# The first tap of a short convolution, moved from VectorE to ScalarE in a fused decoder layer

## The chip, the cores and the metric

The kernel runs on one core of a Trainium2 chip. The metric is the device time of one execution in microseconds (us); less is better. Engine names in the profile: PE is TensorE (PEld its weight loads), DVE is VectorE, ACT is ScalarE, POOL is GpSimd, SP is SyncE.

## The reference

One decoder layer over `x` of shape (16, 256, 128): a Mamba mixer, a cross-attention to 1024 shared context keys with 8 heads, and a mixture of 8 experts, each followed by a residual and a layer norm. The change touches the mixer's depthwise convolution of four taps:

```
proj = hidden_states @ in_proj_w.T
hs, gate = (proj[..., :I], proj[..., I:])                 # I = 256 channels
x = lax.conv_general_dilated(x, conv_w, (1,), [(1, 2)], feature_group_count=I, ...)   # 4 taps
x = x + conv_b[None, :, None]
u = silu(x)
...                                                       # x_proj, three rmsnorms, softplus
h = dA_t * h + dBu_t                                      # scan over 256 steps, 16 states
y = (einsum(h_seq, Cm) + u * D) * silu(gate);  out = y @ out_proj_w.T
...
sim = q k^T; softmax over 1024 keys; attn @ v; Wout       # 8 heads
...
h = x w1; relu^2; w2; weights of the top 2 experts
```

## The kernel before, in words

The kernel is written engine by engine: each engine has its own program, its instructions run in the order in which they are written, and they wait for one another by semaphores. All programs share one loop, `run_pipeline`, over `i` from -3 to 17. In iteration `i` the stages of five sequences of the batch are worked on at once: `jn = i + 3` (input projection), `jf = i + 2` (convolution, gate, projections), `js = i + 1` (the scan over its 16 states), the attention heads of sequence `i` and `i + 1`, `jx = i - 1` and `jo = i - 2` (experts, output). An iteration has eight slots `h`, one attention head each; a list in each engine's program says in which order the slot's pieces come.

The convolution of a sequence is prepared at the end of slot 7: TensorE writes the input projection into the shared PSUM bank `mf` (L658), ScalarE copies it to `hs` in SBUF (`copy_input`, L1100, 128 x 512). In slot 0 of the next iteration VectorE makes the convolution (`convolve_01`, `convolve_23`): channels are two tiles `ct` of 128 rows, so tap 0 with the bias is two `tensor_scalar` instructions (L1399) and the taps 1 to 3 are six `scalar_tensor_tensor` (L1403), 128 x 256 each, all into `vz`. ScalarE takes the logarithm-and-exponent steps of silu from `vz` in slot 1 (`conv_terms`, L1046), and GpSimd multiplies to `u` in slot 2.

Around this runs the attention. A head's scores are made on TensorE in four chunks (`scores`, L416 to L418: three matmuls with 512 columns each), alternately into the two PSUM banks `st0` and `st1`. ScalarE exponentiates each chunk into `p_t` (`exp_scores`, L839) and TensorE multiplies `p_t` by the context (`weigh`, L426, into `gb`). As there are two banks, a chunk may only be written when the exponential of the chunk two before it is done:

```
if due(past := CH * g + c - 1):
    pe.wait_ge(p_ready, past)
```

So chunk 1 of the head that begins in slot 0 waits for the exponential of chunk 3 of the head before, `exp_3`, which is the last piece of ScalarE's slot 7 and stands right behind `copy_input`. In slot 0 TensorE's order is `scores_0`, `weigh_before_2`, `query` (L498 to L500, new queries into `qz`), `scores_1`, `row_scores_0` (L438, into `sm`), and so on. ScalarE's slot 0 begins with `exp_0` and `high_query` (L924, the upper half of the query, which `row_scores_0` waits for). VectorE takes row maxima of `sm` in every slot (`row_max`, L1361), and `low_query` (L1440) is the first piece of its slot 1. In slot 3 ScalarE has `copy_weighed` (L966), `normalise_x2` (L859), `exp_2`, `inverse_rms` (L1011) in a row, and TensorE's `transpose_x2` (L582) waits for the bank that L1011 empties.

The iterations -3 to -1 fill the pipeline: TensorE has little to do there, and VectorE runs the scan of the first sequence. L606 is the output projection of the mixer, which waits for VectorE's `y` (L1477).

Of the kernel before, what the change touches and what calls it, by code (L numbers as in the profile page):

```python
# [7 lines left out]
ALU = mybir.AluOpType  # L8
ACT = mybir.ActivationFunctionType
AX = mybir.AxisListType  # L10

B, L, H = 16, 256, 128
I = 256
CT = I // 128
# [3 lines left out]
K = 4  # L18
# [24 lines left out]
def valid(j):  # L43

    return not isinstance(j, int) or 0 <= j < B


def valid_head(g):
    return not isinstance(g, int) or 0 <= g < B * HEADS


def due(count):

    return not isinstance(count, int) or count > 0
# [17 lines left out]
def use(kind, j):  # L72

    return USES[kind, j] + 1
# [31 lines left out]
def decoder(nc, d, out):  # L106
    with ExitStack() as ctx:
# [6 lines left out]
        def sem(name):  # L114
            return ctx.enter_context(nc.semaphore(name))
# [14 lines left out]
        conv_w, conv_b, dt_b = chan[:, :, 0:K], chan[:, :, K], chan[:, :, K + 1]  # L130
# [29 lines left out]
        hs = sb("hs", [128, CT, L + K - 1])  # L160
        vz = sb("vz", [128, 2 * CT, L])
# [93 lines left out]
        mf_full = sem("mf_full")  # L255
        mf_drained = sem("mf_drained")
        conv_done = sem("conv_done")
        sg_a_ready = sem("sg_a_ready")
        sg_e_ready = sem("sg_e_ready")
        sg_l_ready = sem("sg_l_ready")  # L260
# [7 lines left out]
        u_ready = sem("u_ready")  # L268
# [542 lines left out]
        def _(act):  # L811
            fn = nc.scalar.activation
# [84 lines left out]
            def iteration(i):  # L897
                jn, jf, js, jx, jo = i + 3, i + 2, i + 1, i - 1, i - 2
                for h in range(HEADS):
# [140 lines left out]

                    def conv_terms():
                        if valid(jf) and h == 1:
                            act.wait_ge(conv_done, 2 * K * (jf + 1))
                            if due(past := jf):
                                act.wait_ge(u_ready, past)
                            fn(sg[:, :, :], vz[:, 0:CT, :], ACT.Abs).then_inc(sg_a_ready, 1)  # L1046
                            act.wait_ge(sg_a_ready, jf + 1)
                            fn(sg[:, :, :], sg[:, :, :], ACT.Exp, scale=-1.0).then_inc(sg_e_ready, 1)
                            act.wait_ge(sg_e_ready, jf + 1)
                            fn(sg[:, :, :], sg[:, :, :], ACT.Ln, bias=1.0).then_inc(sg_l_ready, 1)  # L1050
# [10 lines left out]
                    def exp_3():  # L1061
                        if valid_head(g):
                            exp_scores(g, hd, 3)
# [30 lines left out]

                    def copy_input():
                        if valid(jn) and h == 7:
                            if due(past := 2 * K * jn):
                                act.wait_ge(conv_done, past)
                            act.wait_ge(mf_full, use("hs", jn))
                            fn(hs[:, :, 1:1 + L], mf[:, :].rearrange("p (c t) -> p c t", c=CT), ACT.Copy).then_inc(mf_drained, 1)  # L1100

                    if h == 0:
                        exp_0()
                        high_query()
                        decay_a()
                        exp_1()
                        copy_gate()
                        exp_2()
                        decay_b()
                        exp_3()  # L1110
                        max_row()
                        decay_c()
                    elif h == 1:
                        exp_0()
                        high_query()
                        decay_a()
                        positive()
                        square()
                        exp_1()
                        copy_weighed()  # L1120
                        exp_2()
                        decay_b()
                        conv_terms()
                        max_row()
                        decay_c()
                        exp_3()
                    elif h == 2:
                        sigmoid_of_conv()
                        exp_0()
                        high_query()  # L1130
                        inverse_std_2()
                        decay_a()
                        exp_1()
                        exp_2()
                        decay_b()
                        exp_3()
                        max_row()
                        channel_squares()
                        decay_c()
                        normalise_out()  # L1140
                        inverse_std_1()
                    elif h == 3:
                        exp_0()
                        high_query()
                        decay_a()
                        exp_1()
                        copy_weighed()
                        normalise_x2()
                        exp_2()
                        inverse_rms()  # L1150
                        high_x2()
                        decay_b()
                        max_row()
                        decay_c()
                        router_exp()
                        exp_3()
                    elif h == 4:
                        exp_0()
                        high_query()
                        decay_a()  # L1160
                        step_bias()
                        exp_1()
                        layers_of_last()
                        positive_and_square()
                        softplus_terms()
                        exp_2()
                        decay_b()
                        exp_3()
                        max_row()
                        decay_c()  # L1170
                    elif h == 5:
                        exp_0()
                        high_query()
                        positive()
                        decay_a()
                        square()
                        exp_1()
                        copy_weighed()
                        exp_2()
                        decay_b()  # L1180
                        max_row()
                        decay_c()
                        exp_3()
                    elif h == 6:
                        exp_0()
                        high_query()
                        positive()
                        decay_a()
                        square()
                        exp_1()  # L1190
                        gate_terms()
                        exp_2()
                        decay_b()
                        inverse_std_0()
                        exp_3()
                        max_row()
                        decay_c()
                        normalise_x1()
                    elif h == 7:
                        exp_0()  # L1200
                        high_x1()
                        high_query()
                        exp_1()
                        copy_weighed()
                        decay_a_and_skip()
                        exp_2()
                        decay_b()
                        max_row()
                        sigmoid_of_gate()
                        decay_c()  # L1210
                        copy_input()
                        exp_3()

            run_pipeline(iteration, fold)
# [83 lines left out]
        def _(dve):  # L1298
            v = nc.vector
# [91 lines left out]
            def convolve(jf, taps):  # L1391

                dve.wait_ge(mf_drained, use("hs", jf))
                if due(past := jf):
                    dve.wait_ge(u_ready, past)
                for k in taps:
                    for ct in range(CT):
                        if k == 0:
                            v.tensor_scalar(vz[:, ct, :], hs[:, ct, 0:L], conv_w[:, ct, 0:1], conv_b[:, ct:ct + 1],  # L1399
                                            ALU.mult, ALU.add).then_inc(conv_done, 1)  # L1400
                        else:
                            dve.wait_ge(conv_done, 2 * K * jf + CT * (k - 1) + ct + 1)
                            v.scalar_tensor_tensor(vz[:, ct, :], hs[:, ct, k:k + L], conv_w[:, ct, k:k + 1], vz[:, ct, :],  # L1403
                                                   ALU.mult, ALU.add).then_inc(conv_done, 1)

            def iteration(i):
                jf, js, jx, jo = i + 2, i + 1, i - 1, i - 2
                for h in range(HEADS):
# [103 lines left out]

                    def convolve_01():
                        if valid(jf) and h == 0:
                            convolve(jf, (0, 1))

                    def add_heads():
                        if valid_head(g - 2):
# [237 lines left out]
```

## Time and profile before

| | |
|---|---|
| median of 3 runs | 1432.12 us (1431.32 to 1434.19) |
| the profiled execution | 1433.71 us |
| its span, first to last instruction | 1431.9 us |
| TensorE busy | 1304.9 us, 91% |
| VectorE busy | 1236.2 us, 86% |
| ScalarE busy | 931.5 us, 65% |
| GpSimd busy | 859.6 us, 60% |

The profiled execution is 1.8 us longer than its span. Busy shares are averages over stages with different limits; which wait ends last at a place is read from the timeline there.

### The profile page before, as it was taken

The numbers are of one execution on the slowest core, as the hardware profiler recorded it, in microseconds if no ns is written. First come the engines' busy times: TensorE is split into PE (matmuls) and PEld (weight loads), VectorE is DVE, ScalarE is ACT, GpSimd is POOL, SyncE is SP. The second block draws the span as 40 slices with busy tenths as digits, with TensorE's granted clock in tenths as the row PEclk, the third lists the DMA queues.
The fourth block names the chain that finished last, engine by engine and source line by source line (L and its number), as shares of the span: only waits on it lengthen the run. The fifth ranks groups of instructions, "written<-read, shape, count | busy, mean of one in ns | idle before, by whom it ended". The sixth has DMA issues, their size and how long they took to land. (4 is left out here: it accounts for less than half of the span.)

```text
span 1431.9 us, 19664 instructions
## 1 busy us (share of the span) xinstructions
PE 1304.9 (91%) x5696; PEld 856.2 (60%) x5696; DVE 1236.2 (86%) x2308; ACT 931.5 (65%) x2074; POOL 859.6 (60%) x621
## 2 busy tenths in 40 slices
PE   4128999999999999999999999999999999999995
PEld 3015566666666666666666666666666666666664
DVE  3988889898999989898999989899999989887543
ACT  4435666776767676776767677676767677664443
POOL 2876766667656666666656666766666666761000
PEclk9556999999999999999999999999999999999998
DMA  7030302121020302121030302121030302100000
GB/s 238 23 122 4 122 5 92 36 90 42 27 99 4 123 8 90 41 90 37 10 121 5 122 9 89 41 78 49 5 126 5 114 14 89 38 4 1 5 0 8
DMA packets 33931, 79.75 MB, mean 56 GB/s; under 512 B 4864, under 2 KB 16448, under 8 KB 33824
## 3 DMA queue, kind: packets, MB, share of 16 engines
q1 hardware_dynamic: 33376, 78.29, 16.4%
q8 instruction: 47, 0.77, 0.2%
q14 instruction: 60, 0.49, 0.1%
q10 hardware_dynamic: 448, 0.20, 0.1%
HBM read 75.86 MB, written 2.62 MB: 55 GB/s over the span
## 5 line engine op out<-in xcount | busy, mean ns | idle before, releaser
L1234 POOL TENSOR_TENSOR hc<-hst,c_all 128x512 f32<-128x512 f32 x248 | 326.3, 1316 | 377.7 <-DVE hst L1335 377.7
L426 PE MATMUL gb<-p_t,ctx 128*97 128x512 f32 x1024 | 527.9, 597 | 5.4 <-ACT g_t L966 5.4
L1227 POOL TENSOR_TENSOR db<-dtu,b_all 128x512 f32<-128x512 f32 x256 | 410.5, 1607 | 1.3
L1361 DVE TENSOR_REDUCE mx<-sm 128x1 fp32r<-128x1024 f32 x256 | 311.7, 1218 | 88.9 <-PE sm L438 87.5
L839 ACT ACTIVATE p_t<-st 128x512 f32<-128x512 f32 x512 | 296.1, 591 | 132.8 <-PE st L418 129.5
L1335 DVE TENSOR_TENSOR_SCAN hst<-da,db 128x512 f32<-128x512 f32 x256 | 336.3, 1313 | 5.3 <-POOL db L1227 4.2
L416 PE MATMUL st<-q_hi,key_hi 97*128 97x512 f32 x512 | 286.5, 560 | 3.7 <-ACT p_t L839 3.0
L847 ACT ACTIVATE da<-dt,a_neg 128x255 f32<-128x255 f32 x512 | 229.4, 499 | 12.7 <-POOL dt L1269 11.5
L417 PE MATMUL st<-q_lo,key_hi 97*128 97x512 f32 x512 | 203.6, 398 | 0.0
L418 PE MATMUL st<-q_hi,key_lo 97*128 97x512 f32 x512 | 202.4, 395 | 0.0
L438 PE MATMUL sm<-key_hi,q_hi 96*128 96x512 f32 x512 | 189.2, 451 | 7.1 <-DVE mx L1361 3.6
L426 PEld LDWEIGHTS gb<-p_t,ctx 128*97 128x97 f32 x1024 | 156.0, 164 | 54.6 <-ACT p_t L839 12.4
L1346 DVE TENSOR_TENSOR ysum<-ysum,hc 128x512 f32<-128x512 f32 x256 | 172.1, 672 | 0.1
L1059 ACT ACTIVATE q_hi<-sm 1x256 fp32r<-1x256 f32 x128 | 48.2, 377 | 141.4 <-PE sm L670 140.6
L416 PEld LDWEIGHTS st<-q_hi,key_hi 97*128 97x128 f32 x512 | 97.5, 190 | 61.0 <-issue 42.5
L438 PEld LDWEIGHTS sm<-key_hi,q_hi 96*128 96x128 f32 x512 | 84.7, 191 | 73.2 <-issue 43.7
L417 PEld LDWEIGHTS st<-q_lo,key_hi 97*128 97x128 f32 x512 | 98.3, 192 | 38.4 <-issue 35.8
L620 PEld LDWEIGHTS qz<-wvo,g_t 97*128 97x128 f32 x512 | 75.9, 190 | 58.1 <-issue 56.5
L418 PEld LDWEIGHTS st<-q_hi,key_lo 97*128 97x128 f32 x512 | 96.7, 189 | 22.2
L498 PE MATMUL qz<-x_hi,wqk_hi 128*96 128x256 f32 x128 | 81.3, 635 | 4.5 <-DVE x_lo L1426 4.5
L1529 DVE SCALAR_TENSOR_TENSOR acc<-qz,rden,acc 128x128 f32<-128x128 f32 x256 | 78.0, 347 | 4.9 <-DVE rden L1522 0.4
L620 PE MATMUL qz<-wvo,g_t 97*128 97x129 f32 x512 | 78.2, 275 | 0.8 <-ACT g_t L966 0.7
(156 smaller groups left out, 1782.6 us busy)
## 6 DMA issues: line engine op xcount, KB each, us to landing
b_all<-bc_rows SPq DMA_DIRECT2D x64, 512.0 KB, 6.5
c_all<-bc_rows SPq DMA_DIRECT2D x64, 512.0 KB, 7.3
x_t<-in_x_t SPq DMA_DIRECT2D x16, 128.0 KB, 2.0
x_tok<-in_x SPq DMA_DIRECT2D x16, 128.0 KB, 2.2
out<-out_tok SPq DMA_DIRECT2D x16, 128.0 KB, 4.8
w<-in_w SPq DMA_DIRECT2D x2, 512.0 KB, 7.1
p_t<-in_wq_t SPq DMA_DIRECT2D x1, 512.0 KB, 6.0
p_t<-in_wo SPq DMA_DIRECT2D x1, 512.0 KB, 7.6
```

The costliest lines, as they stand in the source:

```text
L416: mm(st[c % 2][:, :], key_hi[:, ks], hi, start=True, stop=False)
L417: mm(st[c % 2][:, :], key_hi[:, ks], lo, start=False, stop=False)
L418: mm(st[c % 2][:, :], key_lo[:, ks], hi, start=False, stop=True).then_inc(st_full, 1)
L426: m = mm(gb[0:CD + 1, :], ctx_1[:, kt, :], p_t[:, kt, :, :].rearrange("p a q -> p (a q)"), start=kt == 0, stop=kt == KT - 1)
L438: m = mm(sm[:, 512 * k:512 * k + 512], q_hi[0:CD, (h // 2) % 2, h % 2, 128 * qt:128 * qt + 128], key_hi[0:CD, 512 * k:512 * k + 512], star ...
L839: fn(p_t[:, CH * (h % 2) + c, :, :], st[c % 2][:, :].rearrange("p (a q) -> p a q", a=2), ACT.Exp).then_inc(p_ready, 1)
L847: m = fn(da[:, n % RING, ct, 1:L], dt[:, ct, 1:L], ACT.Exp, scale=a_neg[:, ct, n:n + 1])
L1227: tt(db[:, n % RING], dtu[:, :, :], b_all[:, n:n + 1, :].to_broadcast([128, CT, L]), ALU.mult).then_inc(db_ready, 1)
L1234: tt(hc[:, n % RING], hst[:, n % RING], c_all[:, n:n + 1, :].to_broadcast([128, CT, L]), ALU.mult).then_inc(hc_ready, 1)
L1335: v.tensor_tensor_scan(rows, decays, drives, 0.0, ALU.mult, ALU.add).then_inc(scan_done, 1)
L1346: v.tensor_tensor(ysum[:, :, :], ysum[:, :, :], hc[:, n % RING], ALU.add).then_inc(ysum_done, 1)
L1361: v.tensor_reduce(mx[:, qt, CD:CD + 1], sm[:, :], AX.X, ALU.max).then_inc(max_ready, 1)
```

## The change

ScalarE makes tap 0 with the bias, as two activations with a per-row scale and a per-row bias, right behind its copy of the input projection and ahead of `exp_3`. They wait for the copy to be complete (ScalarE's own semaphore) and for `u` of the sequence before, the last reader of `vz`. VectorE's tap 1 waits for them through a new semaphore; VectorE counts 6 instructions for each convolution in `conv_done` where it counted 8.

```
                     def copy_input():
                         if valid(jn) and h == 7:
-                            if due(past := 2 * K * jn):
+                            if due(past := 2 * (K - 1) * jn):
                                 act.wait_ge(conv_done, past)
...
+                    def first_tap():
+                        if valid(jn):
+                            act.wait_ge(mf_drained, use("hs", jn))
+                            if due(past := jn):
+                                act.wait_ge(u_ready, past)
+                            for ct in range(CT):
+                                fn(vz[:, ct, :], hs[:, ct, 0:L], ACT.Identity, bias=conv_b[:, ct:ct + 1], scale=conv_w[:, ct, 0:1]) \
+                                    .then_inc(first_tap_done, 1)
...
                         copy_input()
+                        first_tap()
                         exp_3()
...
-                        if k == 0:
-                            v.tensor_scalar(vz[:, ct, :], hs[:, ct, 0:L], conv_w[:, ct, 0:1], conv_b[:, ct:ct + 1],
-                                            ALU.mult, ALU.add).then_inc(conv_done, 1)
+                        if k == 1:
+                            dve.wait_ge(first_tap_done, CT * jf + ct + 1)
                         else:
-                            dve.wait_ge(conv_done, 2 * K * jf + CT * (k - 1) + ct + 1)
-                            v.scalar_tensor_tensor(vz[:, ct, :], hs[:, ct, k:k + L], conv_w[:, ct, k:k + 1], vz[:, ct, :],
-                                                   ALU.mult, ALU.add).then_inc(conv_done, 1)
+                            dve.wait_ge(conv_done, 2 * (K - 1) * jf + CT * (k - 2) + ct + 1)
+                        v.scalar_tensor_tensor(vz[:, ct, :], hs[:, ct, k:k + L], conv_w[:, ct, k:k + 1], vz[:, ct, :],
+                                               ALU.mult, ALU.add).then_inc(conv_done, 1)
...
-                            convolve(jf, (0, 1))
+                            convolve(jf, (1,))
```

ScalarE at the turn from slot 7 of one iteration to slot 0 of the next, in the middle of the program, before (`da` is the decay of the scan, and the two `p_t` in one row are `exp_3` of the old head and `exp_0` of the new one):

```order
940 L847 ACTIVATE da<-dt,a_neg 128x255 [waits scan_done,dt_ready]
941 L847 ACTIVATE da<-dt,a_neg 128x255
942 L1100 ACTIVATE hs<-mf 128x2x256 [waits mf_full,conv_done]
943 L839 ACTIVATE p_t<-st 128x512 [waits st_full] x2
944 L924 ACTIVATE q_hi<-qz 96x256 [waits q_full]
945 L847 ACTIVATE da<-dt,a_neg 128x255 [waits scan_done,dt_ready]
946 L847 ACTIVATE da<-dt,a_neg 128x255
```

The same place of ScalarE now (line numbers are one higher):

```order
958 L848 ACTIVATE da<-dt,a_neg 128x255 [waits scan_done,dt_ready]
959 L848 ACTIVATE da<-dt,a_neg 128x255
960 L1101 ACTIVATE hs<-mf 128x2x256 [waits mf_full,conv_done]
961 L1109 ACTIVATE vz<-hs,chan 128x256 [waits u_ready,mf_drained]
962 L1109 ACTIVATE vz<-hs,chan 128x256
963 L840 ACTIVATE p_t<-st 128x512 [waits st_full] x2
964 L925 ACTIVATE q_hi<-qz 96x256 [waits q_full]
965 L848 ACTIVATE da<-dt,a_neg 128x255 [waits scan_done,dt_ready]
966 L848 ACTIVATE da<-dt,a_neg 128x255
```

The two new activations stand between the copy to `hs` and the two exponentials; nothing else moved on ScalarE.

VectorE at the convolution in slot 0 of the same iteration, before, from the division of the old head (`rden`, `acc`) to the first row maximum of slot 1:

```order
853 L1522 RECIPROCAL rden<-qz 128x2 [waits z_full]
854 L1529 SCALAR_TENSOR_TENSOR acc<-qz,rden,acc 128x128 [waits acc_added,rden_ready]
855 L1529 SCALAR_TENSOR_TENSOR acc<-qz,rden,acc 128x128
856 L1399 TENSOR_SCALAR vz<-hs,chan 128x256 [waits u_ready,mf_drained]
857 L1399 TENSOR_SCALAR vz<-hs,chan 128x256
858 L1403 SCALAR_TENSOR_TENSOR vz<-hs,chan,vz 128x256 [waits conv_done] x2
859 L1403 SCALAR_TENSOR_TENSOR vz<-hs,chan,vz 128x256 [waits conv_done,u_ready,mf_drained]
860 L1403 SCALAR_TENSOR_TENSOR vz<-hs,chan,vz 128x256 [waits conv_done] x3
861 L1440 TENSOR_TENSOR q_lo<-qz,q_hi 96x256 [waits q_hi_ready]
862 L1361 TENSOR_REDUCE mx<-sm 128x1 [waits row_full,sm_full]
```

The same place of VectorE now:

```order
845 L1532 RECIPROCAL rden<-qz 128x2 [waits z_full]
846 L1539 SCALAR_TENSOR_TENSOR acc<-qz,rden,acc 128x128 [waits acc_added,rden_ready]
847 L1539 SCALAR_TENSOR_TENSOR acc<-qz,rden,acc 128x128
848 L1413 SCALAR_TENSOR_TENSOR vz<-hs,chan,vz 128x256 [waits first_tap_done,u_ready,mf_drained]
849 L1413 SCALAR_TENSOR_TENSOR vz<-hs,chan,vz 128x256 [waits first_tap_done]
850 L1413 SCALAR_TENSOR_TENSOR vz<-hs,chan,vz 128x256 [waits conv_done,u_ready,mf_drained]
851 L1413 SCALAR_TENSOR_TENSOR vz<-hs,chan,vz 128x256 [waits conv_done] x3
852 L1450 TENSOR_TENSOR q_lo<-qz,q_hi 96x256 [waits q_hi_ready]
853 L1372 TENSOR_REDUCE mx<-sm 128x1 [waits row_full,sm_full]
```

The two `tensor_scalar` are gone and the first two of the six others wait for ScalarE. TensorE's order is the same, row by row.

## Rows read from the trace of the kernel before

**Rows 1.** Page, part 1: busy us (share of the span) xinstructions.
```profile
PE 1304.9 (91%) x5696; PEld 856.2 (60%) x5696; DVE 1236.2 (86%) x2308; ACT 931.5 (65%) x2074; POOL 859.6 (60%) x621
```

**Rows 2.** Waits of TensorE: line, releaser, us in total, times, longest us.
```profile
PE mf L606 <- DVE y L1477: 15.9, 1, 15.9
...
PE mf L582 <- ACT x L859: 4.9, 3, 4.5
...
PE st L416 <- ACT p_t L839: 3.0, 13, 0.2
```

**Rows 3.** Timeline, slot 7 to slot 0: start us, us, work, [idle before <-releaser].
```profile
676.11 0.60 ACT L1100 ACTIVATE hs<-mf 128x512 f32<-128x512 f32 x1
...
676.60 1.08 ACT L839 ACTIVATE p_t<-st 128x512 f32<-128x512 f32 x2
...
677.25 0.50 PE L416 MATMUL st<-q_hi,key_hi 97*128 97x512 f32 x1 [0.23 <-ACT p_t L839]
```

**Rows 4.** Timeline of ScalarE, slots 2 and 3 of the same iteration.
```profile
703.19 0.38 ACT L1092 ACTIVATE xd_sq<-mf 96x256 f32<-96x256 f32 x1
703.47 0.37 ACT L1093 ACTIVATE xd<-mf 96x256 f32<-96x256 f32 x1
...
708.25 0.60 ACT L966 ACTIVATE g_t<-gb 97x512 f32<-97x512 f32 x1 [0.41 <-PE gb L426]
708.75 0.87 ACT L859 ACTIVATE x<-acc,shift,rstd 128x128 f32<-128x128 f32 x2
709.52 0.58 ACT L839 ACTIVATE p_t<-st 128x512 f32<-128x512 f32 x1
```

**Rows 5.** Group of line L1048: busy us, mean ns of one | idle before us.
```profile
L1048 ACT ACTIVATE sg<-sg 128x512 f32<-128x512 f32 x16 | 10.1, 630 | 0.5
```

**Rows 6.** Timeline of VectorE, slots 0 and 1.
```profile
683.81 1.67 DVE L1399 TENSOR_SCALAR vz<-hs,chan 128x256 f32<-128x256 f32 x2
685.39 2.45 DVE L1403 SCALAR_TENSOR_TENSOR vz<-hs,chan,vz 128x256 f32<-128x256 f32 x6
...
688.49 1.23 DVE L1361 TENSOR_REDUCE mx<-sm 128x1 fp32r<-128x1024 f32 x1 [0.31 <-PE sm L438]
```

**Rows 7.** Timeline of GpSimd beside the same taps.
```profile
683.73 1.27 POOL L1227 TENSOR_TENSOR db<-dtu,b_all 128x512 f32<-128x512 f32 x1
```

**Rows 8.** Line L1399 alone: duration ns min/median/max.
```profile
L1399 DVE TENSOR_SCALAR vz<-hs,chan x32: 401/817/1357, 9.0 to 1172.0; 128x256 f32<-128x256 f32 x32
```

**Rows 9.** Timeline of TensorE in slot 3.
```profile
710.51 0.41 PE L582 MATMUL mf<-ident,x 128*128 128x128 f32 x2 [0.90 <-ACT rms L1011]
```

**Rows 10.** Stretches: us, busy us of PE PEld DVE ACT POOL, PEclk, DMA.
```profile
708.00:714.00 6.00, 5.10 (x26) 3.26 (x24) 5.74 (x9) 4.39 (x12) 5.08 (x5) 1.00 0.03 8
1400.00:1432.00 32.00, 17.42 (x93) 13.91 (x91) 13.68 (x60) 11.91 (x27) 0.73 (x1) 0.79 0.03 9
```

**Rows 11.** Timeline of the filling, iteration -1: VectorE.
```profile
51.87 2.25 DVE L1399 TENSOR_SCALAR vz<-hs,chan 128x256 f32<-128x256 f32 x2
```

**Rows 12.** Stretch of the filling, columns as in rows 10.
```profile
54.00:94.60 40.60, 5.23 (x10) 2.51 (x10) 39.70 (x42) 14.72 (x32) 30.86 (x17) 0.50 0.31 98
```

**Rows 13.** Timeline of iteration 0: ScalarE.
```profile
110.95 0.60 ACT L1100 ACTIVATE hs<-mf 128x512 f32<-128x512 f32 x1
111.44 0.37 ACT L924 ACTIVATE q_hi<-qz 96x256 fp32r<-96x256 f32 x1
```

**Rows 14.** Timeline of iteration 0: TensorE.
```profile
111.87 1.22 PE L438 MATMUL sm<-key_hi,q_hi 96*128 96x512 f32 x2 [2.11 <-ACT q_hi L924]
...
126.11 1.19 PE L438 MATMUL sm<-key_hi,q_hi 96*128 96x512 f32 x2 [1.66 <-DVE mx L1361]
```

**Rows 15.** Timeline of iteration 0: VectorE.
```profile
118.15 1.93 DVE L1399 TENSOR_SCALAR vz<-hs,chan 128x256 f32<-128x256 f32 x2
120.00 4.50 DVE L1403 SCALAR_TENSOR_TENSOR vz<-hs,chan,vz 128x256 f32<-128x256 f32 x6
```

More of the change, by code:

```diff
@@ L257, in decoder @@
         conv_done = sem("conv_done")
+        first_tap_done = sem("first_tap_done")
         sg_a_ready = sem("sg_a_ready")
@@ L1042, in conv_terms @@
                         if valid(jf) and h == 1:
-                            act.wait_ge(conv_done, 2 * K * (jf + 1))
+                            act.wait_ge(conv_done, 2 * (K - 1) * (jf + 1))
                             if due(past := jf):
```

## The prediction

> **What bounds the kernel now.** I read the engines' shares first, then TensorE's own waits, then the timeline around the place of the change. TensorE is busy 91% of the span, VectorE 86%, ScalarE 65% [rows 1]. The table of TensorE's waits is short: what is not one long wait of the filling or of the end (as the 15.9 us for `y`) is a few tenths of a us, repeated in each iteration [rows 2]. So in the middle of the program TensorE is the bound, and a repeated wait costs what it lasts. One of these repeated waits is the one to look at: L416 waits 13 times for ScalarE's `p_t`, 3.0 us in all, 0.2 us at the longest [rows 2]. Thirteen is the number of iterations in which a head ends in slot 7, another begins in slot 0, and an input projection is copied between (`i` from 0 to 12).
>
> The timeline shows this wait in one iteration. The copy to `hs` begins at 676.11 on ScalarE, the exponential `exp_3` follows it at 676.60, and L416 at 677.25 is `scores_1` of the new head: it needs the bank that `exp_3` reads, and TensorE has sat idle for 0.23 us [rows 3]. So `exp_3` is already the last thing for which TensorE waits here. There is no slack: each us by which `exp_3` comes later is a us of TensorE.
>
> **What is added on ScalarE.** The two new activations stand ahead of `exp_3`. Their price, from rows of similar work: a copy of 512 columns lets the next instruction begin after 0.49 us (676.11 to 676.60) [rows 3], one of 256 columns after 0.28 (703.19 to 703.47) [rows 4], so 128 columns are worth 0.105. The nearest operation is L859, an Identity with per-row scale and per-row bias, of 128 columns: two of them from 708.75 until the next instruction at 709.52, 0.385 each [rows 4]. With 128 columns more, one first tap takes 0.385 + 0.105 = 0.49 us from its start to the next one's.
>
> They also wait for the copy's end, where `exp_3` began while the copy was still draining. The same kind of wait, on ScalarE's own last result, is L1048's: 0.5 us of idle time over 16 times, 0.03 each [rows 5]. So tap 0 begins 0.60 + 0.03 = 0.63 us after the copy's start, and `exp_3` 0.63 + 2 x 0.49 = 1.61 after it, in place of 0.49: **1.12 us later**. Bounds: if 256 columns cost no more than 128, 0.63 + 0.77 - 0.49 = 0.91; if the activations don't overlap, each takes some 0.59 (the copy lasts 0.60 where it hands on after 0.49), and it is 0.63 + 1.18 - 0.49 = 1.32. I take the middle one, which is put together from like operations. The other wait of the tap, for `u` of the sequence before, was met in slot 2, five slots earlier, and costs nothing.
>
> Behind the waiting tap stand `exp_3`, `exp_0`, `high_query` and the next decay; all move by the same 1.12 us, and TensorE's `row_scores_0`, which waits for `high_query`, moves with TensorE itself. So it is one delay, not two. 13 x 1.12 = **+14.6 us** (11.8 to 17.2).
>
> **Does the iteration give it back?** What could is a later wait of TensorE whose releaser does not move with TensorE. The largest is L582 in slot 3: 0.90 us [rows 9]. Its releaser L1011 stands in an unbroken row of ScalarE's work that begins at 708.25, with `copy_weighed`, and that one was waiting for TensorE's own L426 [rows 4]. So the wait moves along with TensorE and stays. I take nothing back.
>
> **What is removed from VectorE.** In the middle of the program the two taps take 1.67 us in slot 0 [rows 6]; one alone lasts from 401 to 1357 ns, median 817 [rows 8]. The long ones end with a GpSimd instruction: the taps begin at 683.81, GpSimd's L1227 runs from 683.73 to 685.00 [rows 7], and the first tap ends at about 685.1 (the pair's end less the unblocked 0.40 of the second). So 0.80 of the 1.67 us is the taps' own work and the rest is a wait for GpSimd, which the next VectorE instruction with operands in SBUF may inherit. Either way nothing comes of it here: one instruction behind the convolution VectorE waits 0.31 us for TensorE, at the row maximum at 688.49 [rows 6]. The relief makes this wait longer by 0.8 to 1.67 us, and nobody waits for VectorE in between: `low_query` alone stands there, and TensorE needs its result only behind the row scores of slot 1, which need that row maximum first. If that cover were gone, it would be worth up to 13 x 1.67 = 21.7 us.
>
> The Trainium skill (SBUF — State Buffer, "SBUF: two separate sides") says that VectorE and GpSimd share a port pair under an exclusive lock that is held for a whole instruction; the times of rows 6 and 7 agree. By it the blocked 0.87 us would pass to the next instruction and the sum would be as below; with the taps' whole time taken as saved, the filling (next part) would give back 1.4 us more, +12.0 in place of +13.4.
>
> A rule of the skill speaks against the change: ScalarE: Activation LUTs, "Rules for kernel authors", says to put multiplications and additions on VectorE. The rows go the other way in engine time (median 0.82 us on VectorE, blocked, against an estimated 0.59 on ScalarE) and would make it 2 x 13 x 0.23 = 6 us saved; an unblocked 0.40 would make it 5 us lost. Neither is the sum, as the taps are paid for by the engine that waits.
>
> **The filling.** In iteration -1 VectorE sets the pace: busy 39.70 of 40.60 us behind the convolution [rows 12], and TensorE waits for `y` at its end [rows 2]. The taps took 2.25 us there [rows 11], and ScalarE, with 14.72 us of work in that stretch, can take them. I count the unblocked 0.8 us as gained (0 if GpSimd holds VectorE up anyway, 2.25 if nothing is inherited). In iteration 0 the taps delay `high_query`, which follows the copy at once (111.44) [rows 13], and TensorE's L438 waits 2.11 us for it [rows 14]: +1.12. But then VectorE's convolution, 1.93 and 4.50 us because GpSimd holds up about half of it [rows 15], is what TensorE waits for, 1.66 us at 126.11 [rows 14]. The delay falls into the blocked time, and behind the last block stands one instruction of 0.40 fewer: -0.4 instead of +1.12 (bounds -0.8, both taps' own work and the delay hidden, and +1.12). For the very first sequence the new taps lie on ScalarE between copy and convolution in place of VectorE's, 0 within a tenth.
>
> **The sum.** 14.6 - 0.8 - 0.4 = **+13.4 us**. The profiled execution (span 1431.9, itself 1433.7) would come to a span of 1445.3; it lies 1.6 us above the median of its three runs, within their spread, so the prediction goes from the median: 1432.1 + 13.4 = **1445.5 us**. Bounds: 11.8 - 2.25 - 0.8 = +8.8 and 17.2 + 1.1 = +18.3, 1440.9 to 1450.4.
>
> **The rivals.**
> - *Given back at L582.* If the wait of 0.90 us is not tied to TensorE, it absorbs that much of each delay: 13 x (1.12 - 0.90) - 1.2 = +1.7, 1433.8 us, no change. Against it: `copy_weighed` waited for TensorE [rows 4]. It holds as soon as that wait of 0.41 us belongs to something else. Chance 0.06.
> - *VectorE is what TensorE follows, and it becomes faster.* VectorE is busy 86%. If ScalarE's delay were covered and slot 1 began with TensorE waiting for VectorE, 13 x 0.8 + 1.2 = 11.6 us would be gained: 1420.5. For it: iteration 0 is like that [rows 14]. Against it: in the steady iterations VectorE is the one that waits, 0.31 us [rows 6]; the point from which it decides is where this wait is zero. Chance 0.03.
> - *The clock falls.* The stall becomes 0.23 + 1.12 = 1.35 us of idle TensorE. Behind the 0.90 us of slot 3 the granted clock stays 1.00, that is 2.4 GHz [rows 9, 10]; in the last 32 us, with an idle time of 4.5 us [rows 2], it is 0.79 on average, so some 13.4 us lie at 1.2 GHz [rows 10]. If half of that, 6.7 us, followed each stall, it would cost 3.4 us each time, 13 x 3.4 = 44 more: 1489. 1.35 lies nearer to the 0.90 that did nothing. Chance 0.04.
>
> **How the numbers follow.** The forecast has 0.83, and 0.04 is left for what I don't see. The predicted time is the forecast's. The bounds of its terms make the range 1440 to 1450.5, which holds its 0.83 nearly whole; the rivals lie outside. About 0.2%, 2.9 us, is what a measurement of this kernel can tell from no change. Slower by more: forecast, clock and most of the rest, 0.91; within it: the first rival, 0.06; faster: 0.03.
>
> **What would show it.** Right, if L416 waits 13 times some 1.35 us for `p_t` (17 to 18 us in all); if the new activations last some 0.59 us and begin 0.63 after the copy's start; if the iterations are 1.1 us longer, judged by the copies' starts; if L582 still waits 0.90; if VectorE's wait at the first row maximum of slot 1 grows. Wrong, if L416's wait grows less than `exp_3` moves, if L582's wait shrinks, or if the clock row leaves 1.00 in the middle.

## The result, and the profile after

The changed kernel takes 1446.55 us (median of 4 runs, 1445.80 to 1446.58), the kernel before beside it 1432.58 (1431.32 to 1434.19): ratio 1.0096, 95% interval 1.0078 to 1.0113, slower by 14.0 us. The profiled execution of the changed kernel is its fastest run, 1445.80 us with a span of 1444.0, 12.1 us over the span of before.

TensorE's waits in the changed kernel (line, releaser, us in total, times, longest us; lines of this kernel are one higher than before in most places):

```profile
PE st L417 <- ACT p_t L840: 17.7, 14, 1.4
...
PE mf L583 <- ACT rms L1012: 11.7, 13, 0.9
```

The wait for `p_t` was 3.0 us in 13 times [rows 2] and is 17.7: 14.7 us more, the size of the whole difference. The wait for `y` at the end of the filling is 15.9 us as before, and L583, which is L582 of before, still waits 0.9 us each time. In iteration 0 the row scores L439 wait 3.30 us for the query, 2.11 before [rows 14]: there the step shows at the row scores too. The place, in one iteration in the middle:

```profile
681.30 0.60 ACT L1101 ACTIVATE hs<-mf 128x512 f32<-128x512 f32 x1
681.93 1.09 ACT L1109 ACTIVATE vz<-hs,chan 128x256 f32<-128x256 f32 x2
682.93 1.06 ACT L840 ACTIVATE p_t<-st 128x512 f32<-128x512 f32 x2
683.55 0.50 PE L417 MATMUL st<-q_hi,key_hi 97*128 97x512 f32 x1 [1.35 <-ACT p_t L840]
```

The copy begins at 681.30, the taps 0.63 later, `exp_3` 1.63 later where it was 0.49 [rows 3]; TensorE's wait is 1.35 in place of 0.23. Set side by side, instruction by instruction, TensorE's matmuls fall 1.118 us further behind those of before at L417, and this distance then stays within 0.04 us until the same place of the next iteration, where another such step comes. The next copy follows after 82.23 us; before it was 81.15.

The taps alone (min/median/max ns), and VectorE in slots 0 and 1 of that iteration:

```profile
L1109 ACT ACTIVATE vz<-hs,chan x32: 585/593/601, 8.8 to 1175.8; 128x256 f32<-128x256 f32 x32
```
```profile
690.10 2.50 DVE L1413 SCALAR_TENSOR_TENSOR vz<-hs,chan,vz 128x256 f32<-128x256 f32 x6
692.96 0.42 DVE L1450 TENSOR_TENSOR q_lo<-qz,q_hi 96x256 fp32r<-96x256 f32 x1 [0.36 <-ACT q_hi L925]
694.78 1.23 DVE L1372 TENSOR_REDUCE mx<-sm 128x1 fp32r<-128x1024 f32 x1 [1.40 <-PE sm L439]
```

VectorE's relief turns into waiting here: 0.31 us up to this row maximum before [rows 6], 0.36 + 1.40 now, for TensorE and for ScalarE's half of the query. The two taps had taken 1.67 us [rows 6].

### The profile page after: what moved, and what is told of

The parts are those of the page before. It is cut to its first block and busy times, and to the rows that moved or that the text cites. A ratio compares the mean times of both kernels' runs of the same rounds, so it can differ in the third digit from the quotient of the medians.

```text
span 1444.0 us, 19679 instructions
## 1 busy us (share of the span) xinstructions
PE 1302.4 (90%) x5696; PEld 855.2 (59%) x5696; DVE 1215.3 (84%) x2276; ACT 950.9 (66%) x2106; POOL 842.9 (58%) x621
## 5 line engine op out<-in xcount | busy, mean ns | idle before, releaser
L1238 POOL TENSOR_TENSOR db<-dtu,b_all 128x512 f32<-128x512 f32 x256 | 394.7, 1545 | 1.3
L417 PE MATMUL st<-q_hi,key_hi 97*128 97x512 f32 x512 | 286.4, 559 | 18.2 <-ACT p_t L840 17.7
L848 ACT ACTIVATE da<-dt,a_neg 128x255 f32<-128x255 f32 x512 | 229.2, 499 | 12.8 <-POOL dt L1280 11.5
L439 PE MATMUL sm<-key_hi,q_hi 96*128 96x512 f32 x512 | 188.9, 450 | 6.5 <-ACT q_hi L925 4.5
L417 PEld LDWEIGHTS st<-q_hi,key_hi 97*128 97x128 f32 x512 | 97.5, 190 | 75.6 <-issue 42.5
L439 PEld LDWEIGHTS sm<-key_hi,q_hi 96*128 96x128 f32 x512 | 84.7, 191 | 72.4 <-issue 41.9
```

Of the source, the lines that this page charges most:

```text
L417: mm(st[c % 2][:, :], key_hi[:, ks], hi, start=True, stop=False)
L439: m = mm(sm[:, 512 * k:512 * k + 512], q_hi[0:CD, (h // 2) % 2, h % 2, 128 * qt:128 * qt + 128], key_hi[0:CD, 512 * k:512 * k + 512], star ...
L848: m = fn(da[:, n % RING, ct, 1:L], dt[:, ct, 1:L], ACT.Exp, scale=a_neg[:, ct, n:n + 1])
L1238: tt(db[:, n % RING], dtu[:, :, :], b_all[:, n:n + 1, :].to_broadcast([128, CT, L]), ALU.mult).then_inc(db_ready, 1)
```

## The experiments

Eleven kernels. Each was timed in alternation with the kernel before on the same chip (1432.05 to 1432.88 us there). Line numbers differ between them by a few.

**The added work alone.** The kernel before, with the two activations added at the place of the change:

```
+                            for ct in range(CT):
+                                fn(spare[:, ct, :], hs[:, ct, 0:L], ACT.Identity, bias=..., scale=...).then_inc(spare_done, 1)
...
                         copy_input()
+                        first_tap()
                         exp_3()
```

> The kernel before, with the two activations added at the place of the change, into a spare tile that nobody reads; VectorE still makes all four taps. Theory (VectorE's relief is worth nothing in the middle, about 1.2 us in the filling): the same 13 x 1.12 = 14.6, and in the filling about 1 us more than the changed kernel: +15.7, 1448.1 us. Rival (VectorE's relief is worth 0.8 us or more in each iteration and hides in the measured 14): 1456 us or above.

Measured 1446.87 us, ratio 1.0104 (1.0090 to 1.0118): 14.8 us more than the kernel before beside it, where the change cost 14.0. TensorE's wait is the changed kernel's:

```profile
PE st L418 <- ACT p_t L841: 17.6, 13, 1.4
```

Its iterations are 82.23 us long, as with VectorE relieved. So the whole loss of the middle is the added work at that place, and the relief is worth nothing there. The 0.8 us between the two kernels are no more than their spreads.

**The removed work alone.** Tap 0 is left out of the computation, so that VectorE has six instructions, two `tensor_scalar` (now with tap 1) and four of the others:

```
-                        if k == 0:
-                            v.tensor_scalar(vz[:, ct, :], hs[:, ct, 0:L], conv_w[:, ct, 0:1], ...
+                        if k == 1:
+                            v.tensor_scalar(vz[:, ct, :], hs[:, ct, 1:1 + L], conv_w[:, ct, 1:2], ...
...
-                            convolve(jf, (0, 1))
+                            convolve(jf, (1,))
```

> The convolution without its first tap: VectorE makes three taps, the bias goes into the second, and ScalarE is as before. Left out of the computation: tap 0. Theory: relief in the filling alone, -1 to -2 us, 1431.0 us, no change that can be told; VectorE's wait at the first row maximum of slot 1 grows from 0.31 by 0.8 us, and the iterations keep their length. Rival (VectorE is what TensorE follows): 13 x 0.8 to 13 x 1.67, 1410 to 1422 us.

Measured 1429.62 us, ratio 0.9983 (0.9974 to 0.9992): 2.4 us less, a little more than the 1 to 2 expected. The iterations keep their length (81.1 us), and VectorE waits longer, by the 0.8 us of two instructions:

```profile
683.81 1.23 DVE L1361 TENSOR_REDUCE mx<-sm 128x1 fp32r<-128x1024 f32 x1 [1.09 <-PE sm L438]
```

The gain lies in the filling and in iteration 0: the copy of the fourth sequence begins 178.7 us after that of the first, 181.8 before. Not all of these 3.1 us are VectorE's relief. 1.7 of them lie in iteration 0, between the third copy and the fourth, and there the granted clock also differs between the two profiled executions: from 108 to 132 us it is 0.68 on average in this one and 0.50 in the one of before.

**Half the added work.** One of the two row tiles on ScalarE:

```
-                            for ct in range(CT):
-                                fn(vz[:, ct, :], hs[:, ct, 0:L], ...)
+                            fn(vz[:, 0, :], hs[:, 0, 0:L], ACT.Identity, bias=conv_b[:, 0:1], scale=conv_w[:, 0, 0:1])
...
```

> Only the first of the two row tiles has its first tap on ScalarE; VectorE makes the other. Theory (TensorE pays each us by which exp_3 comes later): the delay is 0.63 + 0.49 - 0.49 = 0.63 us in 13 iterations, +8.2, less about 0.6 in the filling: +7.6, 1440.0 us, and L417 waits 0.23 + 0.63 = 0.86 each time. Rival (the cost is proportional to the number of activations moved): half of the measured 14.0, +7.0, and the wait is 0.79. Rival (only the second tap reaches TensorE, the first lies in slack): 0 to +2.

Measured 1444.16 us (1441.14 to 1445.19), ratio 1.0082 (1.0068 to 1.0096). That missed: +12, not +7.6. The wait at `scores_1` is 0.86 as expected, but each iteration is 82.0 us long, 0.88 more and not 0.63. The profiled execution is the fastest of its kernel, 1441.14 us: its clock is 0.79 on average from 108 to 132 us where it was 0.50 before, and the fourth copy comes early. So the lengths of the later iterations are compared here, and not the spans. Set beside the kernel before, TensorE loses the other 0.26 at the transposition of the row maxima, which waits for VectorE. VectorE's scan in slot 0, in this kernel:

```profile
682.22 1.27 POOL L1238 TENSOR_TENSOR db<-dtu,b_all 128x512 f32<-128x512 f32 x1
...
682.93 1.65 DVE L1346 TENSOR_TENSOR_SCAN hst<-da,db 128x512 f32<-128x512 f32 x1
```

And in the kernel before:

```profile
680.18 2.33 POOL L1227 TENSOR_TENSOR db<-dtu,b_all 128x512 f32<-128x512 f32 x1
680.25 1.21 DVE L1335 TENSOR_TENSOR_SCAN hst<-da,db 128x512 f32<-128x512 f32 x1
```

The scan takes 1.65 us in place of 1.21, in all 13 iterations. GpSimd's multiplication began 0.7 us before it and ends at 683.49, and the scan lasts until about 1.1 us after that. In the kernel before the two began within 0.1 us of each other, and it was GpSimd's multiplication that took longer; in the changed kernel GpSimd begins 1.19 us ahead and is done 0.1 us after the scan begins, and the scan takes 1.21. To see whether VectorE's own other work caused it, the kernel before got the one activation alone, into a spare tile:

```
+                            for ct in range(1):
+                                fn(spare[:, ct, :], hs[:, ct, 0:L], ACT.Identity, bias=..., scale=...).then_inc(spare_done, 1)
```

> The kernel before with one activation ahead of exp_3, into a spare tile; VectorE makes all taps. It tells what the 0.25 us is that each iteration lost beyond the 0.63 of the delay when half of the tap was moved. Theory (at this delay VectorE's scan in slot 0 meets GpSimd's multiplication the other way round and is held up, whoever makes the taps): iterations of 82.0 again, the scan lasts 1.65, 1443.5 us. Rival (VectorE's other order of taps caused it): iterations of 81.75, 1441 us.

Measured 1444.63 us, ratio 1.0083 (1.0069 to 1.0096); iterations of 82.04 us.

```profile
685.24 1.65 DVE L1349 TENSOR_TENSOR_SCAN hst<-da,db 128x512 f32<-128x512 f32 x1
...
688.66 0.24 PEld L672 LDWEIGHTS sm<-ident_r,mx 128*97 128x97 f32 x2 [0.47 <-DVE mx L1375]
```

The same scan of 1.65 us, with VectorE's work unchanged, and again GpSimd's multiplication begins 0.72 us ahead of it. So it is the delay itself, 0.63 us, that lets GpSimd get ahead: this multiplication is not moved by the step at L417 in the same slot, and the scan is. A delay of 1.12 us is past that point. The Trainium skill (SBUF — State Buffer, "SBUF: two separate sides") says that a VectorE instruction with two inputs in SBUF and a GpSimd one that reads SBUF take a shared port pair as an exclusive lock, whoever starts first, for the whole instruction. The trace agrees with one of the two holding up the other: the scan is 0.44 us longer where GpSimd's instruction had still 0.56 us to run. Which one starts first isn't always told by the records: in the kernel before, GpSimd's begins 0.07 us ahead, and it is the one that is held up.

**Twice and one and a half times the added work.** Activations into a spare tile ahead of the two, two of them (four in all) or one (three in all):

```
+                            for ct in range(CT):        # range(1) with three in all
+                                fn(spare[:, ct, :], hs[:, ct, 0:L], ACT.Identity, bias=..., scale=...).then_inc(spare_done, 1)
                             for ct in range(CT):
                                 fn(vz[:, ct, :], hs[:, ct, 0:L], ...
```

> As the changed kernel, but ScalarE makes each first tap twice, the first time into a spare tile that nobody reads: four activations ahead of exp_3. Theory: the delay is 0.63 + 4 x 0.49 - 0.49 = 2.10 us, 13 times, +27.3, less about 1 in the filling: 1458.5 us, L417 waits 2.33 each time and L583 still 0.9. Rival (a longer stall is absorbed by later waits): below 1455. Rival (the longer idle time lets TensorE's clock fall): above 1475, with clock below 1.00 in the middle.

> As the changed kernel, with one more activation, into a spare tile, ahead of the two: three ahead of exp_3. Theory: the delay is 0.63 + 3 x 0.49 - 0.49 = 1.61 us, 13 times, +20.9, less about 1 in the filling; L417 waits 1.84 each time. If the clock holds, 1452.0 us, iterations of 82.7; rival (the clock falls as with four activations): some iterations of 84 or more, and 1457 us or above.

Measured 1472.86 us with four, ratio 1.0288 (1.0272 to 1.0303), and 1463.61 with three, ratio 1.0214 (1.0198 to 1.0230): both above the theory, by 14 and 12 us, though the first stays under the 1475 of its rival. The waits are as expected, 2.33 and 1.84 us. What is new is the clock. Two stretches of the kernel with four, the first with a stall that ends at 780.08, the second behind the clock's fall (columns as in rows 10):

```profile
776.80:781.60 4.80, 2.47 (x11) 1.61 (x10) 1.18 (x3) 4.74 (x12) 4.80 (x4) 1.00 0.00 2
781.60:785.00 3.40, 3.40 (x8) 2.22 (x7) 3.27 (x4) 1.59 (x3) 1.20 (x2) 0.50 0.11 39
```

And one of the kernel with three, 1.4 us behind a stall:

```profile
776.80:780.20 3.40, 3.40 (x9) 2.35 (x8) 3.27 (x4) 1.54 (x4) 1.68 (x2) 0.50 0.13 38
```

The granted clock is 0.50 there, 1.2 GHz. With four activations it fell behind 8 of the 13 stalls, with three behind 6; iterations with a fall are 84.8 us long and without 83.2 (four), 84.4 and 82.7 (three): 1.6 us for each fall. Eight and six falls make 13 and 10 us of the 14 and 12. In the changed kernel and in the one with the added work alone, stalls of 1.35 us, it fell behind none of the 13. So the rival of the falling clock is real, and the change was spared it. Each kernel was profiled once, and equal stalls are followed by a fall in some iterations and not in others: the length of a stall alone doesn't decide, and what else does is not shown.

**The same work in another place.** First behind `exp_3`:

```
                         copy_input()
-                        first_tap()
                         exp_3()
+                        first_tap()
```

> As the changed kernel, with the two activations behind exp_3 in place of ahead of it, so that exp_0 and high_query of the next slot come later and exp_3 does not. Theory (what TensorE waits for next is what counts): L417's wait stays 0.23, but the row scores L439 wait for high_query, which comes 0.98 later: +0.8 to 0.98 in 13 iterations, less 1.2 in the filling, +9 to +11.5, 1442.5 us. Rival (only exp_3 is on the path): 1431 us, no change.

Measured 1444.18 us, ratio 1.0082 (1.0069 to 1.0096): 12.1 us more, a little above the 9 to 11.5 expected.

```profile
680.95 0.50 PE L417 MATMUL st<-q_hi,key_hi 97*128 97x512 f32 x1 [0.23 <-ACT p_t L840]
...
682.67 0.74 PE L439 MATMUL sm<-key_hi,q_hi 96*128 96x512 f32 x2 [0.76 <-ACT q_hi L925]
```

L417 waits 0.23 us as before the change, and L439, for the query that now comes late, 0.76 where it had no wait; iterations are 82.1 us long. `exp_3` is only the first of several things at this place for which TensorE waits in turn.

Then in slot 0, in ScalarE's idle time:

```
                         exp_1()
+                        first_tap()
                         copy_gate()
...
-                        first_tap()
                         exp_3()
```

> As the changed kernel, with the two activations in slot 0, between exp_1 and the copy of the gate, where ScalarE waits 1.04 us for GpSimd anyway; the same work on the same engines. Theory (the place costs, not the work): iterations of 81.1 us, L417's wait back at 0.23, and the filling gains 1 to 2.5 as with the taps left out: 1430.5 us. Rival (ScalarE's added work costs wherever it stands): 1440 us or more.

Measured 1430.91 us (11 runs), ratio 0.9989 (0.9980 to 0.9998); iterations of 81.12 us. The copy of the gate on ScalarE in the kernel before, and the taps and that copy now:

```profile
680.25 0.60 ACT L1039 ACTIVATE vz<-mf 128x512 f32<-128x512 f32 x1 [1.04 <-POOL gate L1277]
```
```profile
677.00 1.10 ACT L1109 ACTIVATE vz<-hs,chan 128x256 f32<-128x256 f32 x2
678.14 0.60 ACT L1040 ACTIVATE vz<-mf 128x512 f32<-128x512 f32 x1
```

The taps stand where ScalarE had waited for GpSimd's gate, and cost nothing: the same work on the same engines, 15 us apart from the changed kernel.

**The copy that stands in the way already.** If what stands ahead of `exp_3` costs TensorE its time, the copy to `hs` does so too. Swapped with `exp_3`, in the kernel before:

```
-                        copy_input()
                         exp_3()
+                        copy_input()
```

> The kernel before, with exp_3 ahead of the copy of the input projection instead of behind it; VectorE makes all taps. Theory: L416's wait of 0.23 goes, but the row scores L438 right behind it wait for high_query, which comes at the same time as before, so they begin no sooner: no change, 1432.0 us, and the 0.23 turns up as a wait of L438 or its weight loads. Rival (the wait is worth its size): 13 x 0.23 = 3.0 us gained, 1429.0; 6.0 if TensorE's weight load counts, which waits 0.46.

Measured 1432.68 us (10 runs), ratio 1.0002 (0.9993 to 1.0011): no change. L416 no longer waits at this place, and in its stead L438 waits 0.28 us:

```profile
676.47 0.74 PE L438 MATMUL sm<-key_hi,q_hi 96*128 96x512 f32 x2 [0.28 <-ACT q_hi L924]
```

And put behind the query as well, in slot 0:

```
                         exp_0()
                         high_query()
+                        copy_input()
                         decay_a()
...
-                        copy_input()
                         exp_3()
```

> The kernel before, with the copy of the input projection in slot 0 behind high_query, so that exp_3, exp_0 and high_query all come 0.49 us sooner; VectorE makes all taps. Theory: both of TensorE's waits at this place go, 0.23 to 0.46 in 13 iterations, 3 to 6 us gained, the gate projection does not wait for the copy (it begins over 1 us behind high_query): 1427.5 us. Rival (the gate projection then waits for the copy, which empties its bank): no change, 1432.

Measured 1428.30 us, ratio 0.9972 (0.9959 to 0.9984); iterations of 80.8 us, 0.33 less. That is less than the 0.49 us by which ScalarE's pieces come sooner: TensorE gives back 0.16 at the transposition of the row maxima.

**Both moves.** The late copy and the taps in slot 0:

> Both moves together: the copy of the input projection in slot 0 behind high_query (1428.3 alone), and the first tap on ScalarE in slot 0 between exp_1 and the copy of the gate (1430.9 alone). Theory: iterations of 80.8 us as with the late copy, and the gain of the filling, 1 to 2 us, on top: 1427.0 us, below both kernels. Rival (the two moves want the same idle time of ScalarE, and the gate's copy or exp_2 comes late): 1430 us or more.

Measured 1426.22 us (1425.79 to 1427.36), ratio 0.9956 (0.9944 to 0.9969): 20 us below the changed kernel and faster than the kernel before by 0.44%. Iterations are 80.8 us long, as with the late copy alone; what is gained over that kernel, 2.1 us between the first copy and the last, lies mostly (1.8 us) between the second copy and the fifth.

## Why the prediction came out as it did

- **One delay per iteration, paid by TensorE.** Held. The step was 1.12 us by the sum and is 1.118 at L417; it happens 13 times. Ten of the twelve iterations between the fourth copy and the last grew by 1.08 to 1.13 us, the first of them by 0.77 and the last by 0.97. But "each us by which `exp_3` comes later is a us of TensorE" is not a general rule: 0.63 us cost 0.88, because VectorE's scan then met GpSimd. The prediction did not look at that meeting; that 1.12 us lies past it was luck.
- **The price of a tap.** Held: 0.593 us long against some 0.59, 0.63 after the copy's start, 1.00 for both before `exp_3` begins against 0.98.
- **Nothing is given back at L582.** Held: 11.7 us in 13 times, as before. The wait moves with TensorE.
- **VectorE's relief is worth nothing in the middle.** Held, and shown from both sides: with the added work alone the iterations are as long as with both, and with the removed work alone as long as before.
- **The filling gives back 0.8 + 0.4.** The total came near (the copy of the fourth sequence begins at 189.06 us in place of 190.14, 1.1 less), but its first term was mis-sized and for a wrong reason, so the total is in part luck. Of the 1.1 us, 0.1 lie ahead of the first copy, where nothing was changed. 0.36 lie between the second and the third copy, where 0.8 was counted. That is the relief: of the kernels that still copy in slot 7, the three others in which VectorE makes all taps have 73.56 to 73.60 us there, like the kernel before (73.56), and the five in which ScalarE makes both first taps 73.19 to 73.22. The sum had two instructions of 0.40 saved in VectorE's convolution of iteration -1. In fact its six remaining instructions took longer than all eight had (2.25 [rows 11] and 2.45), before and now:

```profile
52.66 6.03 POOL L1227 TENSOR_TENSOR db<-dtu,b_all 128x512 f32<-128x512 f32 x2
...
54.04 2.45 DVE L1403 SCALAR_TENSOR_TENSOR vz<-hs,chan,vz 128x256 f32<-128x256 f32 x6
```
```profile
51.75 5.12 DVE L1413 SCALAR_TENSOR_TENSOR vz<-hs,chan,vz 128x256 f32<-128x256 f32 x6
```

  More than the whole wait for GpSimd passed to them. What was gained came later: GpSimd's two multiplications beside them were done at 55.4 us in place of 58.7. That this is what brings the next copy forward is argued, not tested:

```profile
52.57 2.84 POOL L1238 TENSOR_TENSOR db<-dtu,b_all 128x512 f32<-128x512 f32 x2
```

  The lower bound of this term, no gain, was right about the convolution; the likeliest value was not. In the middle nothing was inherited: 2.50 us for the six against 2.45.

  The other 0.59 us lie in iteration 0, between the third copy and the fourth, where -0.4 was counted for one instruction fewer. That the +1.12 is hidden there held. What the 0.59 are is open: with the added work alone, and no relief, the same stretch is 0.28 us shorter too, and the granted clock from 108 to 132 us is 0.69 on average in the changed kernel's execution and 0.50 in that of before.
- **The sum.** 14.6 - 1.2 = 13.4 against 14.0 measured. The two profiled executions differ by 12.1 us in span, less than the medians, as before's lies above its median and the other below its own. Their last copies differ by 11.7. Behind the last copy comes one more step of 1.1, which should make 12.8; some 0.7 of it is missing at the end, where the clock was granted at 0.83 on average over the last 32 us in place of 0.79 [rows 10]. That lies in this one execution, and that the clock is the cause is not tested.

Of the rivals, the one in which the wait at L582 absorbs the delay and the one in which TensorE follows VectorE are refuted. The one of the clock did not occur, but its mechanism is there, as the kernels with three and four activations show; its price there is 1.6 us for each fall, where 3.4 was estimated. That 1.35 us "lies nearer to the 0.90 that did nothing" was a guess that came out; 1.84 would not have been safe.

## What to carry to other kernels

Before moving work to an engine that is idle a third of its time, look up what is behind the place in that engine's order: if the engine that sets the pace already waits for the next piece there, be it for 0.2 us, added work is paid for once per iteration. Here 1.12 us were paid in full, and delays of 0.63, 1.61 and 2.10 us cost more than their size. A few pieces later the same work was free. Taking work off an engine gained nothing in the stretch where that engine's next wait is for the one that sets the pace. And where one wait is removed, look for the next instruction that waits for the same row of work: moving the copy behind one of two such pieces changed nothing, behind both it gained 0.33 us in each iteration.

## What the runs showed of the hardware

- A stall of TensorE can have a second price. Idle times of 1.35 us left the granted clock at 1.00 in all 13 iterations; of 1.84 us, it fell to 0.50 behind 6 of 13, of 2.33 us behind 8 of 13, at 1.6 us each.
- A delay of 0.63 us cost 0.88 in each iteration and one of 1.12 cost 1.10: how VectorE's scan meets GpSimd's multiplication (1.21 or 1.65 us) depends on the phase between the engines, so the cost of a delay does not grow evenly with it.
